# A fused pre-norm attention and feed-forward block: merge first on VectorE, and a new order for the head, the last pair of heads and the tail

## The diff under test

In every step but the first and last few, `merge(n)` and `mask_pt(n - 1)` stand ahead of `ot_lo(n - 2)` on VectorE. In the head, the values of the chunks 0 and 1 are projected before the second half of the input is transposed, the value fills run one step sooner, the tables are awaited one by one (sine and cosine have semaphores of their own), and the weights of head 1 are loaded behind all tables. In the last pair, the splits of the weights of head 15 and of the last output weights go one step sooner on ScalarE and GpSimd, the output chunks of the first tokens come earlier (`o_at` is the order in which chunks are made), and `add_out` stands ahead of the reciprocal. In the tail the second layer norm of the first half and its transposes come before or in the last step, and the products of `ffn1` stand between the last transposes, weighings and output chunks. The semaphores and the split load function are left out below.

```diff
@@ -201,18 +202,22 @@
         def fills(n):
 
             if n >= LP:
-                return ((("v", 4 * PAIRS - 3),), (("v", 4 * PAIRS - 2),), (("v", 4 * PAIRS - 1),),
-                        (("o", 4 * PAIRS - 8),), (("o", 4 * PAIRS - 7), ("o", 4 * PAIRS - 6)),
-                        (("o", 4 * PAIRS - 5), ("o", 4 * PAIRS - 4)), (("o", 4 * PAIRS - 3),), ())[n - LP]
+                e = 4 * PAIRS
+                return ((("v", e - 3),), (("v", e - 2),), (("v", e - 1),), (("o", e - 8),), (("o", e - 7),),
+                        (("o", e - 4), ("o", e - 3)), (("o", e - 6),), (("o", e - 5),))[n - LP]
+            if n < 2:
+                return (("v", n + 2),)
             p, s = n // 8, n % 8
             if s == 7:
                 return (("v", 4 * p + 4),)
             if s < 3:
-                return (("v", 4 * p + s + 1),)
+                return (("v", 4 * p + s + 1),) if p > 0 else ()
             return (("o", 4 * p + s - 7),) if p > 0 else ()
 
-        in_banks = [("v", 0)] + [f for n in range(STEPS) for f in fills(n)]
+        in_banks = [("v", 0), ("v", 1)] + [f for n in range(STEPS) for f in fills(n)]
         in_banks += [("o", 4 * PAIRS - 2), ("o", 4 * PAIRS - 1)]
+
+        o_at = {i: at for at, i in enumerate(i for kind, i in in_banks if kind == "o")}
 
         def before_in_bank(kind, i):
             at = in_banks.index((kind, i))
...
@@ -286,14 +293,16 @@
             sp.dma_start(ident_sb[:], ident).then_inc(ident_in, 16)
             for i in range(2, 4):
                 sp.dma_start(xres[:, 2 * i:2 * i + 2], xv[:, 2 * i:2 * i + 2]).then_inc(x_in[i], 16)
-            load_tables(0)
+            load_table(0, sin_sb)
             load_v(0)
+            load_table(0, cos_sb)
+            load_table(1, sin_sb)
+            load_table(1, cos_sb)
             load_head(1)
-            load_tables(1)
             swap(0)
-            swap(1)
             sp.dma_start(in_prev_sb[:], in_prev).then_inc(mask_in, 16)
             sp.dma_start(mask_sb[:].rearrange("p b q -> p (b q)"), mask_t).then_inc(mask_in, 16)
+            swap(1)
             swap(2)
...
@@ -359,7 +368,7 @@
             def bank_free(kind, i):
                 user = before_in_bank(kind, i)
                 if user is not None:
-                    pe.wait_ge(v_copied if user[0] == "v" else wo_added, user[1] + 1)
+                    pe.wait_ge(*((v_copied, user[1] + 1) if user[0] == "v" else (wo_added, o_at[user[1]] + 1)))
 
             def project(m, split=None):
                 head, c = chunk(m)
@@ -507,8 +516,9 @@
             keep_warm(VO[0], 7)
             project(0, 0)
             project(1)
+            project_v(0)
+            project_v(1)
             transpose_x(0, 1)
-            project_v(0)
             project(2, KD)
             project(3)
             for n in range(STEPS):
@@ -520,16 +530,20 @@
                 if n + 4 < CHUNKS:
                     project(n + 4)
                 fill(n)
+                if n == STEPS - 1:
+                    transpose_x(1, 0)
                 if n > 0:
                     weigh_v(n - 1)
-            project_out(4 * PAIRS - 2)
-            transpose_probs(STEPS - 1)
-            transpose_x(1, 0)
-            weigh_v(STEPS - 1)
             ffn1(0)
             ffn1(1)
+            transpose_probs(STEPS - 1)
+            ffn1(2)
+            weigh_v(STEPS - 1)
+            ffn1(3)
+            project_out(4 * PAIRS - 2)
+            ffn1(4)
             project_out(4 * PAIRS - 1)
-            for k in range(2, NF):
+            for k in range(5, NF):
                 ffn1(k)
             ffn2(0)
             transpose_x(1, 1)
...
@@ -616,12 +630,13 @@
 
             nc.scalar.preload_act_table(ACT.Exp)
             qkhi(0)
+            xt_hi(0, 0)
             vhi(0)
-            xt_hi(0, 0)
+            copy_v(0)
+            xt_hi(0, 1)
+            copy_v(1)
+            rothi(0)
             qkhi(1)
-            xt_hi(0, 1)
-            copy_v(0)
-            rothi(0)
             rothi(1)
             rothi(2)
             for n in range(STEPS):
...
@@ -629,6 +644,10 @@
                 if n >= 2:
                     ot_hi(n - 2)
                 exps(n)
+                if n == STEPS - 1:
+                    xt_hi(1, 0)
+                    ot_hi(n - 1)
+                    nc.scalar.preload_act_table(ACT.Gelu)
                 if n > 0:
                     for kind, i in fills(n - 1):
                         if kind == "v":
@@ -640,21 +659,19 @@
                     qkhi(2 * p + 2)
                 if s == 3 and p < PAIRS - 1:
                     vhi(p + 1)
-                if s == 5 and p < PAIRS - 1:
+                if s == (4 if p == PAIRS - 2 else 5) and p < PAIRS - 1:
                     qkhi(2 * p + 3)
                 if s == 7 and p < PAIRS - 1:
                     ohi(p)
-                if s == 3 and p == PAIRS - 1:
+                if s == 2 and p == PAIRS - 1:
                     ohi(p)
                 if 10 <= n < 18:
                     abs_sums(n - 10)
-            ot_hi(STEPS - 2)
-            nc.scalar.preload_act_table(ACT.Gelu)
-            xt_hi(1, 0)
-            ot_hi(STEPS - 1)
             act.wait_ge(bias_in, 32)
             for k in range(2 * NF):
                 gelu(k)
+                if k == 1:
+                    ot_hi(STEPS - 1)
                 if k % 2 == 1:
                     ghi(k)
                 if k == NF - 1:
...
@@ -756,15 +773,17 @@
 
             def add_out(w):
                 c = w % 4
-                dve.wait_ge(wo_done, w + 1)
+                dve.wait_ge(wo_done, o_at[w] + 1)
                 ts = slice(2 * c, 2 * c + 2)
                 tt(xres[:, ts], VO[w % 2][:].rearrange("p (t d) -> p t d", t=2), xres[:, ts], ALU.add).then_inc(wo_added, 1)
 
-            def thresholds():
+            def mean_sums():
                 dve.wait_ge(mean_done, 1)
                 for k in range(2):
                     nc.vector.tensor_reduce(mean_abs[:, k:k + 1], PT[:, 256 + 4 * k:260 + 4 * k], AX.X,
                                             ALU.add).then_inc(mean_read, 1)
+
+            def thresholds():
                 dve.wait_ge(mean_read, 2)
                 nc.vector.tensor_scalar(thr[:, :, 0], mean_abs[:], EPS_Q, 0.5, ALU.max, ALU.mult)
                 nc.vector.tensor_scalar(thr[:, :, 1], mean_abs[:], EPS_Q, -0.5, ALU.max, ALU.mult).then_inc(thr_done, 1)
...
@@ -799,22 +818,27 @@
                 tile_stats(0, t)
             moments(0, 0)
             normalise(0, 0)
-            for t in range(4, NT):
-                tile_stats(0, t)
+            tile_stats(0, 4)
+            tile_stats(0, 5)
+            xt_lo(0, 0)
+            tile_stats(0, 6)
+            tile_stats(0, 7)
             moments(0, 1)
-            xt_lo(0, 0)
+            dve.wait_ge(sin_in[0], 32)
+            times_sin(0)
+            dve.wait_ge(cos_in[0], 16)
+            times_cos(0)
             normalise(0, 1)
-            dve.wait_ge(tab_in[0], 48)
-            for m in range(2):
-                times_sin(m)
-                times_cos(m)
+            times_sin(1)
+            times_cos(1)
+            rotate(0)
             xt_lo(0, 1)
-            rotate(0)
+            rotlo(0)
             rotate(1)
-            rotlo(0)
-            dve.wait_ge(tab_in[1], 48)
+            dve.wait_ge(sin_in[1], 32)
             times_sin(2)
             rotlo(1)
+            dve.wait_ge(cos_in[1], 16)
             times_cos(2)
             dve.wait_ge(nothing_set, 1)
             dve.wait_ge(mask_in, 32)
@@ -823,56 +847,69 @@
             times_cos(3)
             dve.wait_ge(no_prev_set, 1)
             for n in range(STEPS):
-                if n >= 2:
-                    ot_lo(n - 2)
-                merge(n)
-                if n == STEPS - 1:
+                if n == STEPS - 2:
                     add_out(4 * PAIRS - 3)
                     tile_stats(1, 2)
                     tile_stats(1, 3)
-                    moments(1, 0)
+                if n == STEPS - 1:
+                    ot_lo(n - 2)
+                    normalise(1, 0)
+                merge(n)
                 if n > 0:
                     mask_pt(n - 1)
                 if n == MEANS_AT:
-                    thresholds()
+                    mean_sums()
+                if 1 < n < STEPS - 1:
+                    ot_lo(n - 2)
+                if n == STEPS - 2:
+                    moments(1, 0)
                 if n + 4 < CHUNKS:
                     times_sin(n + 4)
+                if n >= LP + 4:
+                    for kind, w in fills(n - 1):
+                        if kind == "o" and w != 4 * PAIRS - 3 and w != 4 * PAIRS - 4:
+                            add_out(w)
                 inverse_sum(n)
                 if n + 4 < CHUNKS:
                     times_cos(n + 4)
-                if 0 < n < STEPS - 1:
+                if 0 < n < LP + 4:
                     for kind, w in fills(n - 1):
                         if kind == "o":
```

(55 more changed lines are left out.)

## The program it belongs to

```
x = hidden_states                                # 1024 x 256, f32
h = layernorm(x)                                 # no scale, no shift, eps 1e-5
q, k, v = h @ wq, h @ wk, h @ wv                 # 16 heads of 128
q, k = rotary(q), rotary(k)
attn = softmax(where(0 <= q_pos - k_pos < 128, q @ k.T / sqrt(128), lowest))
x = x + concat(attn @ v) @ wo
h = layernorm(x)
x = x + gelu(h @ q3(w1).T + b1) @ q3(w2).T + b2  # 1024 wide; q3: ternary, round(w / mean|w|) in -1..1
```

## Baseline

| what | before |
|---|---|
| time, median of 3 runs | 381.81 us (381.13 to 382.01) |
| the profiled execution: time, span | 381.72 us, 379.7 us |
| TensorE busy | 348.8 us, 92% |
| VectorE, GpSimd, ScalarE busy | 265.8, 223.9, 207.6 us |
| granted TensorE clock, mean | 0.973 |
| chain that ended last, by engine | PE 61%, DVE 14%, ACT 12% |

### One profiled run, no edit

How to read it: one execution, slowest core, us unless ns; L and a number is a source line. 1 busy time by engine, 2 the same in 40 slices (tenths; PEclk the granted TensorE clock), 3 DMA queues, 4 the chain that set the end, 5 groups by cost and what they waited for, 6 DMA issues and landing times.

```text
span 379.7 us, 6922 instructions
## 1 busy us (share of the span) xinstructions
PE 348.8 (92%) x2410; PEld 322.2 (85%) x2410; DVE 265.8 (70%) x607; ACT 207.6 (55%) x626; POOL 223.9 (59%) x182
## 2 busy tenths in 40 slices
PE   6878889999999999999999999999979986579996
PEld 6767669999889999999999999999869986576986
DVE  5776767667668877888788767766847743649682
ACT  2335665676775556656655665666526651236270
POOL 2318677766566778988899766777645650041200
PEclk9899999999999999999999999999989998869999
DMA  7465555443332433333333333333212310000011
GB/s 218 115 160 146 140 152 154 114 97 85 81 73 72 102 93 85 84 85 83 85 83 85 85 88 90 93 90 87 56 28 58 83 29 0 2 1 0 2 55 55
DMA packets 29025, 31.25 MB, mean 82 GB/s; under 512 B 3392, under 2 KB 20288, under 8 KB 28992
## 3 DMA queue, kind: packets, MB, share of 16 engines
q1 hardware_dynamic: 28992, 30.82, 32.1%
HBM read 12.98 MB, written 1.05 MB: 37 GB/s over the span
## 4 chain that ended last, share of the span: by engine, by line
PE 61%; DVE 14%; ACT 12%; DMA 4%; SPq 3%; issue 2%; POOL 1%; DVEq 0%
PE PR L376 16%; PE OT L451 10%; PE VO L408 10%; PE VO L391 8%; PE SC L426 8%; DMA swapped<-by_sin 3%; PE PT L437 3%; ACT probs L587 2%; DVE gT_lo L755 2%; ACT probs L580 2%; ACT gT_hi L575 2%; PE VO L498 2%; DVE probsT L748 2%; DVE SC L734 1%; DMA v_raw<-in_wv 1%
## 5 line engine op out<-in xcount | busy, mean ns | idle before, releaser
L917 POOL TENSOR_TENSOR gT_lo<-turn,gT_hi 128x512 fp32r<-128x512 f32 x62 | 81.9, 1321 | 54.2 <-ACT gT_hi L575 53.9
L912 POOL TENSOR_TENSOR turn<-turn,swapped 128x512 f32<-128x512 f32 x62 | 80.2, 1293 | 32.4 <-DMA swapped<-by_sin 32.3
L580 ACT ACTIVATE probs<-SC,negmax 128x128 f32<-128x128 f32 x128 | 45.9, 363 | 81.2 <-DVE negmax L737 81.2
L755 DVE TENSOR_TENSOR gT_lo<-OT,gT_hi 128x256 fp32r<-128x256 f32 x64 | 27.2, 425 | 76.8 <-ACT gT_hi L599 76.6
L451 PE MATMUL OT<-probsT,v_sb 128*128 128x128 f32 x480 | 66.7, 282 | 8.0 <-DVE probsT L748 8.0
L451 PEld LDWEIGHTS OT<-probsT,v_sb 128*128 128x128 f32 x480 | 60.6, 196 | 10.9 <-DVE probsT L748 10.8
L376 PE MATMUL PR<-xT_hi,qk_lo 128*128 128x512 f32 x128 | 55.9, 436 | 4.7 <-POOL qk_lo L899 3.2
L587 ACT ACTIVATE probs<-probs,rinv 128x128 f32<-128x128 f32 x128 | 44.5, 395 | 25.0 <-DVE rinv L742 24.9
L376 PE MATMUL PR<-xT_hi,qk_hi 128*128 128x512 f32 x128 | 51.0, 398 | 0.0
L376 PE MATMUL PR<-xT_lo,qk_hi 128*128 128x512 f32 x128 | 50.5, 394 | 0.0
L748 DVE TENSOR_TENSOR probsT<-PT,mask_sb 128x512 f32<-128x512 f32 x64 | 43.6, 681 | 3.5 <-PE PT L437 3.5
(11 more groups left out here) (114 smaller groups left out, 838.7 us busy)
## 6 DMA issues: line engine op xcount, KB each, us to landing
swapped<-by_sin SPq DMA_DIRECT2D x128, 128.0 KB, 2.3
qk_raw<-in_wq SPq DMA_DIRECT2D x16, 128.0 KB, 2.6
qk_raw<-in_wk SPq DMA_DIRECT2D x16, 128.0 KB, 2.8
v_raw<-in_wv SPq DMA_DIRECT2D x8, 256.0 KB, 3.0
o_raw<-in_wo SPq DMA_DIRECT2D x8, 256.0 KB, 2.9
xres<-in_x SPq DMA_DIRECT2D x4, 256.0 KB, 3.4
w_raw<-in_w1t SPq DMA_DIRECT2D x4, 256.0 KB, 3.2
w_raw<-in_w2t SPq DMA_DIRECT2D x4, 256.0 KB, 3.0
```

The lines of the kernel that those rows point to most:

```text
L580: nc.scalar.activation(probs[n % 2][:, i], SC[n % 2][:, i * 256 + P:(i + 1) * 256], ACT.Exp, bias=negmax[:, n % 2, i:i + 1], accum_out=row ...
L755: tt(oT_lo(head)[:, ts], OT[:, 0:256], oT_hi(head)[:, ts].bitcast(F32), ALU.subtract).then_inc(otlo_done, 1)
L912: tt(turn[m % 4][:], turn[m % 4][:], swapped[m % 2][:], ALU.add).then_inc(rot_done, 1)
L917: tt(rot_lo(head, c % 2)[:, half_of(c)], turn[m % 4][:], rot_hi(head, c % 2)[:, half_of(c)].bitcast(F32), ALU.subtract).then_inc(rotlo_don ...
```

## Timing with the edit

The kernel now needs 5.5% less time.

| | before | after |
|---|---|---|
| time, median | 381.91 us (381.13 to 382.15, 4 runs) | 360.74 us (359.99 to 361.98, 4 runs) |
| ratio after to before | | 0.9452, 95% interval 0.9422 to 0.9482 |
| profiled execution: time, span | 381.72 us, 379.7 us | 360.54 us, 358.8 us |
| granted TensorE clock, mean | 0.973 | 0.990 |

A forecast was written before the change was run, and what follows sets the result against it. TensorE was taken to bound the middle, and a chain through the other engines the last four steps. From 381.8 us, gains of 7 (last four steps), 4 (tail) and 1 (head) gave 369.8 us, range 364.5 to 375.5 us.

The forecast's parts named there:

- TensorE bounds the middle, so a new order gives nothing there: Between 100 and 200 us TensorE is busy 98.97 of 100 us, so reordering VectorE gains nothing there.
- The last four steps: Last projection to last scores: TensorE idle 6.4 us, low clock worth 2.1 us; 7 of 8.5 us gained.
- From step 63 to the end: Last scores to second layer: idle 5.5 us, clock worth 3.0 us; VectorE becomes the limit, 4 of 8.5 us gained.
- The head: TensorE idle 7.0 us at the start; two value chunks fill it, merge skips the low half; 1 us gained.
- The way in which it might have been slower: Merge awaiting scores costs 0.2 us in 60 steps (12 us), tail gain is lost: 383 us; chance of slower 0.04.

## Review

### Why the forecast had the direction right and the size wrong

The cause of the measured 21.2 us (381.9 to 360.7 us, ratio 0.9452, interval 0.9422 to 0.9482) is that TensorE no longer stands for single late instructions of other engines, 0.2 to 3 us at a time, and no longer loses its clock behind them. The largest parts with a run of their own are a new order of the last output chunks (5.5 us alone), one early split of the weights of head 15 (5.6 us) and the merge ahead of the low half on VectorE (3.7 us); one split in the head, moved the wrong way, took 3.5 us back. The granted clock fell after several of these waits, to 0.82 in step 54 and 0.88 in steps 60 to 62; TensorE's busy time fell from 348.8 to 340.5 us for the same 2410 products. By place, from the two traces (20.9 us of span): 8.6 us in steps 60 to 62, 5.1 us from step 63 to the end, 5.0 us in step 54, 2.4 us in steps 14 to 21, and -0.1 us in the head. The forecast was 12 us, 369.8 us with a range down to 364.5; the time lies below it. Of the 9 us of difference, 7.4 are in the middle, 1.6 in the last four steps and 1.1 from step 63 on, and the head is 1.1 us the other way.

- **"TensorE bounds the middle, so a new order gives nothing there": this step failed, and it is most of the miss.** It was read from one window, 98.97 us busy of 100 between 100 and 200 us, and stretched over all steps from 1 to 59. The middle gave 7.4 us. Of these, 5.0 us are in a single step at 273 us, outside the window: head 15's weights, wanted two steps sooner than those of other heads, since heads 14 and 15 are interleaved, were split on GpSimd behind a low half and a rotation, whose swap transfer took 2.32 us. With only these splits put back one step, the kernel took 366.3 us instead of 360.7, and step 54 again 9.71 us instead of 4.63, with a wait of 3.3 us. The list of TensorE's waits before named it (3.2 us for the low half of these weights), and so did the slices of the page, where busy share and clock dip at two places before the end and not at one. The diff moved just this instruction, and the sum had no term for it.
- **The rest of the middle, 2.4 us, in steps 14 to 21.** The high half of the attention output was late in some of these steps, and the low half, the merge and the mask stood behind it. With only the low half put back ahead of the merge the kernel took 364.4 us, 3.7 us more, 1.8 us of it in these steps. ScalarE also sums absolute values in steps 10 to 17, which may be what made the high half late; no run shows it. Another 0.4 us are in step 21, and no run says what gave them. In the 100 us window that the forecast used there was 1.03 us of idle time; after the change it is 0.
- **The last four steps: forecast 7 us, measured 8.6 us in steps 60 to 62; a near miss in size, and in part a miss in the reason.** 1.4 of the 8.6 us are a chunk of twelve products that moved into step 63, so on like work it is 7.2 us: 4.7 us of idle time and 2.4 us of clock (TensorE was busy 15.72 us before and 11.87 us after). The forecast laid it on the merge ahead of the low half and on the adds ahead of the reciprocal, and named the banks that are wanted later only in passing. With the adds of three chunks put back the kernel took 360.73 us against 360.74, with the low half put back these steps took 13.2 us against 13.6, and with both put back the kernel took 364.6 us, 0.2 us more than with the low half alone. One of its four executions took 368.1 us, though: a swap transfer of 4.15 us reached TensorE through both, so they are not worth nothing in every execution. The new order of the output chunks carries most of it: alone, in the kernel before, it cut steps 60 to 62 from 22.14 to 16.09 us in the trace of its fastest execution, the moved chunk included, and the kernel by 5.5 us in the median (ratio 0.987, interval 0.9818 to 0.9923). In the old order each of the steps 60 to 62 made a chunk whose bank was freed by an add of the same step, behind its exponentials; that made waits of 6.4 us and the low clock. In the new order step 60 has one chunk, in a bank that is free, and step 61 one such wait in place of two; the waits fell to 3.9 us, and the clock stayed at 1.00. The 2.5 us that are left fall mostly in step 62 (5.98 us with the chunk order alone, 3.86 us in the kernel after). By the chain, its chunk then still waited for an add behind the exponentials of step 62, which the kernel after has at the end of step 61; moving only that add wasn't run, so this is read from the chain and not shown.
- **From step 63 to the end: forecast 4 us, measured 5.1 us; near.** With the chunk that moved into step 63 counted, it is 6.5 us. VectorE was named as the limit that would keep half of the idle time. The trace agrees: in the last stretch after, 312.42 to 334.27 us, TensorE is idle 2.3 us, all of it until VectorE is done with something, and VectorE is busy 18.71 of 21.85 us. With the chunk order alone the stretch from step 63 on took 50.24 us in place of 51.72 (the trace of the fastest execution again); the other 3.6 us are what is left for the new order of norm, transposes and first-layer products, which wasn't run by itself.
- **The head: forecast 1 us of gain, measured 0.1 us of loss.** Two larger terms work against each other. The merge first gave 2.3 us by step 12 (it is lost when the low half is put back). The other way went the split of head 1's weights, put behind a rotation that waits for a swap transfer: TensorE waited 3.7 us for it, and the clock from 25 to 30 us was 0.51. With that one split put back ahead of the rotation, and nothing else changed, the kernel took 357.25 us, 3.5 us less, 3.2 us of it by step 12. The forecast looked at the later load of these weights; the cost was in GpSimd's order. The two terms leave 0.9 us of loss; the 0.8 us between that and the 0.1 us are not assigned. Between three traces with one and the same head, step 12 starts 0.6 us apart (78.15 to 78.75 us).
- **The way in which it might have been slower** (a merge that waits for its scores holds back what stands behind it, 0.2 us in 60 steps) did not occur: steps 22 to 53 took 146.61 us before and 146.62 us after.

Most of these waits have one form: an instruction that TensorE needs, and that was ready, stood behind others in the list of its engine. The Trainium skill, in "PSUM — Partial Sum Buffer", section "Engine vs sequencer instructions", calls the queues of ScalarE, VectorE and GpSimd strict FIFO. The trace agrees: GpSimd started the split of head 15's weights at 276.5 us, when the rotation ahead of it was done, though the high half that it needs had been there since 274.2 us. The rotation is not the whole of that wait: GpSimd was busy with the low half ahead of it until 275.0 us, so by estimate a split put just ahead of the rotation would have saved 276.5 - 275.0 = 1.5 of the 3.2 us; a whole step sooner, as the diff has it, took away all of them.

### What to carry to other kernels

A busy share near one over a long window says nothing of a single step outside it: go through the whole list of the bounding engine's waits, the single ones of 3 us too, and ask of each whether the diff moves its releaser. On an in-order engine look at what stands ahead of the instruction that is waited for, above all anything that waits for a transfer. One short split taken a step sooner was worth 5.0 us in one place, and one put back ahead of a rotation 3.5 us in another. Where a result bank is reused, its order of use against the adds that free it can matter more than the order within the step: here 4.6 us on like work in one trace against nothing for three adds put back. And when a stretch is compared before and after, count the products in it: a chunk that moved out of it looks like a gain.

### What the runs showed of the hardware that was not expected

A single wait can cost more than its length. In step 54 TensorE stood for 3.2 us, and the step was 5.0 us longer: the six projection products behind the wait took 2.72 us in place of 1.39, and the twelve of the output chunk 1.91 us in place of 1.42. In the head the kernel after, with a wait of 3.7 us, had a granted clock of 0.51 from 25 to 30 us, and with the wait removed 1.00. Not every wait does it, and not always as much. The new chunk order alone left two waits, the longer of 2.5 us, and the clock of these steps stayed at 1.00. And the same wait of 3.7 us in the head was followed by a clock of 0.66 from 25 to 35 us in the kernel after and of 0.83 in the run with the three adds put back, which has the same head. The two levels of the clock are 1.2 and 2.4 GHz, and 2.72 against 1.39 us is close to the one against the other. The Trainium skill, "TensorE: Matmul & The Clock Gate", section "What's actually happening", says that the clock that follows TensorE's activity is either at half or at full rate; the windows' 0.82 and 0.88 are then stretches of both, which agrees with products of 1.39 us and of 2.72 us in one kernel.
